# Moving a chain of matrix powers to the start of an eight-core graph network kernel and parking it in DRAM

## The chip, the cores and the metric

The kernel runs on eight cores of one Trainium2 chip. Each core has five engines that follow their own instruction streams and meet at semaphores: TensorE (PE, matmuls), VectorE (DVE), ScalarE (ACT), GpSimd (POOL) and SyncE (SP), which here only issues DMAs. The metric is the device time in microseconds (us) of the slowest of the eight cores; a profile gives for each core the span from its first to its last instruction.

## What is computed

Sixteen graphs of 512 nodes with 128 features pass through four residual layers that share one 512 x 512 matrix `adj`. Each core runs the batch statistics of layer 0 over all sixteen graphs and finishes two of its own. Cut to what matters here:

```python
h = relu(layernorm(x)); x = x + L0(h)   # degree-normed adj, two linear maps with batch norm
h = relu(layernorm(x)); x = x + L1(h)   # two graph convolutions, then LSTMs of lengths 1 to 4
h = relu(layernorm(x)); x = x + L2(h)   # eight Euler steps
h = relu(layernorm(x)); x = x + L3(h)   # three convolutions with adj*adj

# L0: degree of each node
A_norm = A + eye(n)
deg = sum(A_norm, axis=0) + sum(A_norm, axis=1) - diagonal(A_norm)
A_hat = A_norm * rsqrt(deg)[:, None] * rsqrt(deg)[None, :]

# L2: one Euler step, eight times
h = x @ fc_in_w.T + fc_in_b
w_eff = w * clip(d, 0, 1) @ w.T
f = sigmoid(alpha)[:, None] * 0.5 * (adj @ h - h) + h @ w_eff - h + x0
h = h + dt * f
```

## The kernel before, in words

Every engine has its program written out by hand in one function, `graph_stack_kernel`, in blocks that follow each other; order on an engine is program order, and `wait_ge` on a semaphore is the only thing that holds an instruction back. Matrices of the sensitive products are split in a high and a low part, and `products` (lines 54 to 58) issues three matmuls for one product: 56 high x high, 57 and 58 the cross terms.

**Start (lines 326 to 645).** SP loads `adj` in four row tiles, `As[:, t]`, with graph 0 of `x` behind tile 0 and the rest behind tile 3 (lines 333 to 349). PE warms up with 7 matmuls (490), then sums the columns of `adj`: line 497 multiplies each 128 x 128 block (stationary) with 128 columns of ones (moving), so that the sums come out as one value a partition in `bank[u][:, 0:1]`. It fills the wait that follows with 18 transposes (`keep_running`, 486). DVE sums the rows (651), adds row and column sums to `deg` (695), ACT takes the root (577), DVE the reciprocal (702), DVE and ACT scale the rows of `adj` by it (706, 582), PE turns the scaled tiles (506), ACT and DVE make high and low parts (606, 714), and the first aggregation of layer 0 starts (528). The layer norm of graph 0 shares DVE and ACT with this: statistics (656, 663), root (571), `ln_rstd` (678, 680), applied (595). From then on PE goes through `w1` and `agg` for sixteen graphs (542 to 548).

**Middle (952 to 1193).** After layer 0's second linear map (965), PE squares the diffusion matrix P in four tiles `power_tile(2, u)` of 12 matmuls each (893), turns the output of layer 0 (980), and runs layer 1: `aggregate_rows`, L999 (`Wg`), `aggregate` of `G1`, `products` with `Wg1`. Between these stand the steps of a chain, `chain_step` (916): with Q = `wT` scaled by `d` times `w`, step i computes F = `fc_n` x Q^i, R = `fcb_all` x Q^i and Q^(i+1) = Q^i x Q, three fp32 matmuls of 128 columns, two instructions each. `chain_copy` (930, DVE) or `chain_copy_on_act` (938) writes them scaled by a binomial coefficient to `C`. Steps 0 to 7 stand in this part, step 8 (without Q) in the LSTM. The first quarter (`EARLY`) of cube tile 0, `power_tile(3, 0)`, is the last PE work of this block.

**LSTM (1310 to 1569).** `first_step` of both graphs (nine matmuls each), the other three quarters of cube tile 0 (`between(0)`), `second_x_part` (1328), then nine steps with an x part (1357 to 1362) and an h part (1370). `BETWEEN` (1305) puts chain step 8 and cube tile 1 behind step 2 and cube tile 2 behind step 5. POOL builds from the powers of Q the sums for M (1550 to 1562). The last cube tile comes after the LSTM.

SP issues the DMAs of a queue in order; its program waits at 352 for the last graph of layer 0 before it loads the LSTM weights, and at 1622 for the second aggregation.

Of the kernel before, what the change touches and what calls it, by code (L numbers as in the profile page):

```python
# [5 lines left out]
def graph_stack_kernel(nc, d):  # L6
# [42 lines left out]
    assert d["vectors"].shape == (P, NVEC)  # L49
# [16 lines left out]
    with ExitStack() as top:  # L66
# [31 lines left out]
        vec = KEEP.take("vec", [P, NVEC])  # L98
        lstm_bias = KEEP.take("lstm_bias", [P, 4 * SKIPS])
        eps_col = KEEP.take("eps_col", [P, 1])  # L100
        root_col = KEEP.take("root_col", [P, 1])
        stats = KEEP.take("stats", [P, 2, NT, 6])
# [14 lines left out]
        wT = KEEP.take("wT", [P, D])  # L117
        wTd = KEEP.take("wTd", [P, D])
        fc_n = KEEP.take("fc_n", [P, D])
# [21 lines left out]
        PMAT = Region(MAT.end, 2 * MATRIX)  # L141
        PT_raw, PT = PMAT.take_raw2("PT", [P, NT, N])
# [105 lines left out]

        def Q(i):
            return ident[:] if i == 0 else C[:, STEPS + 1 - i, 2]  # L250
# [18 lines left out]
        s_l2w = sem("l2_weights_loaded")  # L269
# [8 lines left out]
        s_col = sem("column_sums_ready")  # L278
# [21 lines left out]
        WARM = (7, 18)  # L300
# [26 lines left out]
        def _(sp):  # L327
# [20 lines left out]
            sp.dma_start(wT[:], d["L2_wT"]).then_inc(s_l2w, 16)  # L348
            sp.dma_start(fc_n[:], d["L2_fc"]).then_inc(s_l2w, 16)
# [7 lines left out]
        def _(pool):  # L357
# [3 lines left out]
            pool.wait_ge(s_const, 3)  # L361
# [6 lines left out]
            def self_loops(t):  # L368
                pool.wait_ge(s_off, t + 1)
                pool.wait_ge(s_row, t + 1)  # L370
                nc.gpsimd.tensor_tensor(diagonal_block(t), diagonal_block(t), ident[:], ALU.add).then_inc(s_loop, 1)

            for t in range(NT):
# [3 lines left out]
                if t > 0:  # L377
                    self_loops(t - 1)
            self_loops(NT - 1)
            half = slice(0, NT // 2)  # L380
            pool.wait_ge(s_xn[0], 1)
            nc.gpsimd.tensor_copy(HN[0][0][:, half], XN[0][:, half]).then_inc(s_half, 1)
            pool.wait_ge(s_half, 1)
            nc.gpsimd.tensor_tensor(HN[0][1][:, half], XN[0][:, half], as_f32(HN[0][0][:, half]), ALU.subtract).then_inc(s_half, 1)
# [98 lines left out]
        def _(pe):  # L483
            def keep_running(n):
                for _ in range(n):
                    nc.tensor.transpose(bank[7][:, 0:P], ident[:], ident[:])
# [4 lines left out]
            for t in range(NT):  # L491
                pe.wait_ge(s_A[t], 16)
                pe.wait_ge(s_off, t + 1)
                for u in range(NT):
                    rows_t = A_offdiag[:, t] if u == t else As[:, t, u * P:(u + 1) * P]

                    last = nc.tensor.matmul(bank[u][:, 0:P], rows_t, ones[:], start=(t == 0), stop=(t == NT - 1))  # L497
                    if t == NT - 1:
                        last.then_inc(s_col, 1)
            pe.wait_ge(s_const, 4)  # L500
            keep_running(WARM[1])
            pe.wait_ge(s_deg, NT)
# [6 lines left out]
            def agg(q, s):  # L509
                pe.wait_ge(s_hn[s], 2 * q + 2)  # L510
                if (s, q) == (0, 1):
                    pe.wait_ge(s_half, 3)
                aggregate(bank[s][:], HN[s], AhT).then_inc(s_agg, 1)

            def w1(q, s):
                b = 2 * q + s
                pe.wait_ge(s_alo, b + 1)
                for h in range(C1):
# [5 lines left out]
            pe.wait_ge(s_half, 2)  # L524
# [5 lines left out]
            agg(0, 1)  # L530
            pe.wait_ge(s_loop, 2 * NT)
# [3 lines left out]
            def alphas_to_all_rows():  # L535
                pe.wait_ge(s_ad, NT)
                for t in range(NT):
# [22 lines left out]
        def _(act):  # L560
            act.dma_start(vec[:], d["vectors"]).then_inc(s_vec, 16)
            act.wait_ge(s_const, 4)
# [10 lines left out]
            def beside_second_graph(tile):  # L573

                if tile == 0:
                    act.wait_ge(s_deg, NT)
                    nc.scalar.activation(dstd[:], deg[:], ACT.Sqrt).then_inc(s_sig, 1)
                elif tile == 1:
                    act.wait_ge(s_deg, NT + 1)
                    for t in range(SCALED_BY_DVE, NT):  # L580
                        act.wait_ge(s_loop, t + 1)
                        nc.scalar.activation(As[:, t], As[:, t], ACT.Identity, scale=dinv[:, t:t + 1]).then_inc(s_rows, 1)

            def ln_apply(s, q):
                if q == 0 and s == 1:
                    beside_second_graph(0)
                act.wait_ge(s_rstd, 2 * group(q, s) + 2)
                if q == 1 and s == 0:
                    act.wait_ge(s_half, 2)
                if q > 0:  # L590
                    act.wait_ge(s_hn[s], 2 * q)
                for t in range(NT):
                    if q == 0 and s == 1 and t == 1:
                        beside_second_graph(t)
# [3 lines left out]

            ln_std(0)
            ln_apply(0, 0)  # L600
            ln_std(1)
            ln_apply(1, 0)
# [5 lines left out]
            for u in range(NT):  # L608
                AhT_hi(u)
            act.wait_ge(s_w, 64)  # L610
# [17 lines left out]
            agg_hi(0, 0)  # L628
            ln_std(group(1))
# [18 lines left out]
        def _(dve):  # L648
# [33 lines left out]

            row_sum(0)
            stats_of(0, 0).then_inc(s_mv, 1)
            row_sum(1)
            aggregated(0)
            row_sum(2)
            ln_rstd(0)
            row_sum(3)
            stats_of(0, 1).then_inc(s_mv, 1)  # L690
            aggregated(1)
            dve.wait_ge(s_row, NT)
            for u in range(NT):
                dve.wait_ge(s_col, u + 1)
# [1405 lines left out]
```

## Time and profile before

| | us |
|---|---|
| three runs, median (lowest, highest) | 290.48 (290.45, 291.98) |
| profiled execution, its own time | 291.35 |
| its span, slowest core (core 7) | 289.0 |
| its span, fastest core (core 6) | 285.8 |
| busy on core 7: PE, DVE, ACT, POOL | 277.1, 199.0, 169.1, 126.6 |

The time of an execution is 2.35 us more than the slowest span. Rows of a timeline give start, duration, engine, line, output and inputs, count, and in brackets the idle time before with what ended it. A 128-column fp32 matmul is two instructions. The duration of a PE row reaches to the modelled end of its last matmul, so that rows overlap; the pace is read from one start to the next.

### The profile page before, as it was taken

How to read it: one execution, taken by the hardware profiler on the slowest of the kernel's cores; microseconds unless marked ns; L12 is line 12 of the kernel's file. 1: busy time of each engine (PE TensorE's matmuls, PEld its weight loads, DVE VectorE, ACT ScalarE, POOL GpSimd, SP SyncE). 2: the span in 40 equal slices, each digit the busy share in tenths (PEclk: the TensorE clock that was granted, in tenths of full speed). 3: DMA queues.
4: the chain of work that ended last, by engine and by line, in shares of the span. 5: the costliest groups of instructions: out<-in, count | busy, mean ns of one | idle time of the engine just before them, and what ended most of it. 6: DMA issues, size and time to landing. Idle time of an engine off the chain costs nothing.

```text
span 289.0 us, 3963 instructions; the slowest of 8 cores (285.8 to 289.0 us)
## 1 busy us (share of the span) xinstructions
PE 277.1 (96%) x1362; PEld 224.7 (78%) x1362; DVE 199.0 (69%) x529; ACT 169.1 (58%) x335; POOL 126.6 (44%) x154
## 2 busy tenths in 40 slices
PE   7599999999999999999999999989999999999996
PEld 6588888888875446788878677778889898888896
DVE  1588898999588998684657566676799766523412
ACT  2476887799847999167248565756844125423330
POOL 1438799889741878717989100050008201000000
PEclk9999999999999999999999999999999999999999
DMA  6999000000150000000040000004000000000002
GB/s 102 316 335 329 24 0 3 0 1 0 41 215 1 0 0 0 3 0 2 0 145 0 0 2 0 0 3 128 0 2 0 0 2 0 0 2 0 0 0 75
DMA packets 4195, 12.53 MB, mean 43 GB/s; under 512 B 592, under 2 KB 2000, under 8 KB 3280
## 3 DMA queue, kind: packets, MB, share of 16 engines
q1 hardware_dynamic: 4032, 12.26, 13.3%
q8 instruction: 11, 0.18, 0.3%
q14 instruction: 8, 0.07, 0.1%
q10 hardware_dynamic: 144, 0.02, 0.1%
HBM read 11.76 MB, written 0.52 MB: 42 GB/s over the span
## 4 chain that ended last, share of the span: by engine, by line
PE 80%; DVE 9%; ACT 6%; issue 3%; DMA 1%; POOL 0%; DVEq 0%; ACTq 0%; POOLq 0%
PE bank L56 19%; PE bank L58 19%; PE bank L57 19%; PE bank L965 7%; PE bank L1370 3%; PE bank L1972 2%; PE bank L497 2%; DMA H<-adj_dram 1%; ACT bank L1413 1%; ACT lstm_gate_g L1413 1%; ACT lstm_tanh L1423 1%; DVE WqT_lo L1801 1%; PE bank L1328 1%; DVE bank L1473 1%; DVE lstm_h L1483 1%
## 5 line engine op out<-in xcount | busy, mean ns | idle before, releaser
L595 ACT ACTIVATE XN<-x_rest,shift,rstd 128x128 f32<-128x128 f32 x56 | 23.1, 487 | 4.4 <-DVE shift L680 4.4
L56 PE MATMUL bank<-AhT_hi,HN_hi 128*128 128x512 f32 x64 | 25.2, 394 | 0.3 <-DVE AhT_lo L714 0.3
L58 PE MATMUL bank<-AhT_hi,HN_lo 128*128 128x512 f32 x64 | 24.9, 390 | 0.0
L57 PE MATMUL bank<-AhT_lo,HN_hi 128*128 128x512 f32 x64 | 24.9, 389 | 0.0
L1029 ACT ACTIVATE Y<-H,bn_shift,bn_scale 128x512 f32<-128x512 f32 x32 | 23.1, 801 | 1.3 <-DVE bn_shift L1086 0.9
L965 PE MATMUL bank<-Y,W2T 128*128 128x512 f32 x48 | 21.5, 594 | 0.1
L626 ACT ACTIVATE H<-bank,vec 128x512 f32<-128x512 f32 x32 | 20.9, 682 | 0.8 <-PE bank L58 0.3
L400 POOL TENSOR_TENSOR HN_lo<-XN,HN_hi 128x512 fp32r<-128x512 f32 (+1 forms) x14 | 17.8, 1270 | 7.1 <-DVE HN_hi L734 7.1
L1413 ACT ACTIVATE bank<-bank,lstm_bias 128x256 f32<-128x256 f32 (+2 forms) x28 | 15.0, 537 | 9.1 <-PE bank L1370 7.7
L727 DVE BATCH_NORM_STATS2 st<-H 128x6 f32<-128x512 f32 x30 | 18.8, 678 | 0.2
L965 PEld LDWEIGHTS bank<-Y,W2T 128*128 128x128 f32 x48 | 9.0, 190 | 10.8 <-issue 7.4
L1370 PE MATMUL bank<-lstm_h,WhhT 128*128 128x256 f32 (+2 forms) x48 | 14.7, 449 | 2.6 <-DVE lstm_h L1483 2.6
L721 DVE TENSOR_TENSOR AG_lo<-bank,AG_hi 128x512 fp32r<-128x512 f32 x16 | 10.9, 684 | 7.4 <-ACT AG_hi L620 7.4
L56 PEld LDWEIGHTS bank<-AhT_hi,HN_hi 128*128 128x128 f32 x64 | 12.0, 188 | 3.3 <-issue 0.6
L1370 PEld LDWEIGHTS bank<-lstm_h,WhhT 128*128 128x128 f32 x48 | 8.7, 189 | 6.9 <-DVE lstm_h L1483 3.8
L58 PEld LDWEIGHTS bank<-AhT_hi,HN_lo 128*128 128x128 f32 x64 | 12.0, 188 | 2.5
L57 PEld LDWEIGHTS bank<-AhT_lo,HN_hi 128*128 128x128 f32 x64 | 12.0, 188 | 2.4
L620 ACT ACTIVATE AG_hi<-bank 128x512 fp32r<-128x512 f32 x16 | 9.4, 590 | 7.3 <-PE bank L58 7.3
L56 PE MATMUL bank<-AG_hi,W1T_hi 128*128 128x512 f32 x32 | 12.7, 396 | 0.1
L58 PE MATMUL bank<-AG_hi,W1T_lo 128*128 128x512 f32 x32 | 12.5, 390 | 0.0
L57 PE MATMUL bank<-AG_lo,W1T_hi 128*128 128x512 f32 x32 | 12.5, 389 | 0.0
L1139 DVE BATCH_NORM_STATS2 st<-bank 128x6 f32<-128x512 f32 x16 | 10.9, 688 | 2.1 <-PE bank L58 1.0
(351 smaller groups left out, 854.2 us busy)
## 6 DMA issues: line engine op xcount, KB each, us to landing
x_rest<-x_dram SPq DMA_DIRECT2D x3, 1024.0 KB, 12.9
H<-adj_dram SPq DMA_DIRECT2D x4, 256.0 KB, 8.5
AT_raw<-adjT_dram SPq DMA_DIRECT2D x1, 1024.0 KB, 17.4
P_raw<-adj_dram SPq DMA_DIRECT2D x1, 1024.0 KB, 20.0
WihT<-L_WihT_dram SPq DMA_DIRECT2D x1, 1024.0 KB, 5.4
WqT_raw<-adjT_dram SPq DMA_DIRECT2D x1, 1024.0 KB, 4.8
WhhT<-L_WhhT_dram SPq DMA_DIRECT2D x1, 768.0 KB, 6.8
X<-x_dram SPq DMA_DIRECT2D x2, 256.0 KB, 7.3
```

Of the source, the lines that this page charges most:

```text
L56: nc.tensor.matmul(out, w[0], m[0], start=first, stop=False)
L57: nc.tensor.matmul(out, w[0], m[1], start=False, stop=False)
L58: return nc.tensor.matmul(out, w[1], m[0], start=False, stop=last)
L400: nc.gpsimd.tensor_tensor(HN[s][1][:, ts], XN[s][:, ts], as_f32(HN[s][0][:, ts]), ALU.subtract).then_inc(s_hn[s], 1)
L595: last = nc.scalar.activation(XN[s][:, t], xin(2 * q + s)[:, t], ACT.Relu, bias=shift[:, s, t:t + 1], scale=rstd[:, s, t:t + 1])
L626: nc.scalar.activation(H1[:, h, b], bank[2 + 2 * s + h][:], ACT.Identity, bias=col("b1", h)).then_inc(s_h1, 1)
L721: nc.vector.tensor_tensor(AG[s][1][:], bank[s][:], as_f32(AG[s][0][:]), ALU.subtract).then_inc(s_alo, 1)
L727: last = nc.vector.bn_stats(st1[:, h, b], H1[:, h, b])
L965: last = nc.tensor.matmul(w2_bank(b)[:], W2T[:, h], Y1[b % 4][:, h], start=(h == 0), stop=(h == C1 - 1))
L1029: nc.scalar.activation(Y1[b % 4][:, h], H1[:, h, b], ACT.Relu, bias=bn_shift[:, h:h + 1], scale=bn_scale[:, h:h + 1]).then_inc(s_y, 1)
L1370: nc.tensor.matmul(bank[st.banks + g][:, 0:st.cols], WhhT[:, st.p - 2, g * P:(g + 1) * P], h_step[:, 0:st.cols], start=False, stop=True).t ...
L1413: nc.scalar.activation(to, place, ACT.Tanh if g == G_ else ACT.Sigmoid, bias=lstm_bias[:, 4 * (p - 1) + g:4 * (p - 1) + g + 1]).then_inc(s ...
```

## The change

- `wT` and `fc_n` come with `vectors` in one load from ACT's queue (24 KB become 152 KB) instead of two loads of 64 KB at the end of SP's list.
- Column sums: `ones[:, 0:1]` is stationary and the rows of `adj` move, 512 columns a tile, so that the sums come out as one row on one partition. ACT copies this row to SBUF, PE turns it with four matmuls of one row and one column, and DVE adds it to the row sums in one instruction. The row sum of tile 3 goes from DVE to ACT.
- The chain is done at the start: Q, Q^2, Q^3 and Q^4, Q^5 to Q^8 in four PE steps (`powers_of_Q`) with DVE copies, three of them ahead of the column sums of tile 1; then F and R for all powers in four matmuls of 512 columns and two of 128 (`Q_times`), two of the wide ones behind the turned sums, one behind the turned tiles of `adj`, one behind the second aggregation. ACT and DVE copy them to `C0`, which lies where P transposed comes later. SP stores `C0` to DRAM (1.77 MB); the POOL instructions that write P transposed wait for it. SP loads it back to `C` in the middle of layer 0's second linear map, and DVE scales F and R in seven instructions during layer 1.
- DVE makes the statistics and the root of graph 0's norm before the row sums of tiles 1 and 2. POOL splits all of graph 0, where DVE did half.
- PE waits for all constants before it warms up, and the 18 transposes are gone.
- The chain steps in layer 1 and the LSTM are gone. Square tile 2 has its first quarter ahead of the wait for the last batch statistics, square tile 3 is done in one piece, cube tile 0 stands in pieces between the parts of layer 1, cube tile 1 in `between(0)`, cube tile 2 behind step 2, nothing behind step 5.

The core of the diff (the copies on DVE and ACT are as told above):

```diff
@@ PE, start
-            pe.wait_ge(s_const, 1)
-            for _ in range(WARM[0]):
+            pe.wait_ge(s_const, 5)
+            for _ in range(WARM):
                 nc.tensor.matmul(bank[7][:, 0:P], ones[:], ones[:], start=True, stop=True)
-                for u in range(NT):
-                    rows_t = A_offdiag[:, t] if u == t else As[:, t, u * P:(u + 1) * P]
-                    last = nc.tensor.matmul(bank[u][:, 0:P], rows_t, ones[:], start=(t == 0), stop=(t == NT - 1))
-            keep_running(WARM[1])
+                parts = [(t * P, (t + 1) * P, A_offdiag[:, t])]
...
+                for k, (a, b, rows_t) in enumerate(parts):
+                    last = nc.tensor.matmul(bank[0][0:1, a:b], ones[:, 0:1], rows_t, start=(t == 0 and k == 0),
+                                            stop=(t == NT - 1), skip_group_check=True)
+            column_sums(0)
+            for n in range(3):
+                powers_of_Q(n)
+            for t in range(1, NT):
+                last = column_sums(t)
+            last.then_inc(s_crow, 1)
+            powers_of_Q(3)
+            pe.wait_ge(s_sig, 3)
+            for u in range(NT):
+                last = nc.tensor.matmul(bank[1][:, u:u + 1], XN[1][0:1, u], ones[0:1, 0:1], start=True, stop=True)
+            last.then_inc(s_crow, 1)
+            Q_times(fc_n, bank[7][:], C0[:, 5:STEPS + 1, 2]).then_inc(s_chain, 1)
+            Q_times(fcb_all[:], bank[6][:], C0[:, 5:STEPS + 1, 2]).then_inc(s_chain, 1)
+            pe.wait_ge(s_Q, 4)
+            Q_times(fc_n, bank[5][:, 0:D], ident[:])
+            Q_times(fcb_all[:], bank[5][:, D:2 * D], ident[:]).then_inc(s_chain, 1)
...
+            Q_times(fc_n, bank[4][:], C0[:, 1:5, 2]).then_inc(s_chain, 1)
             pe.wait_ge(s_hn[0], 2)
...
             agg(0, 1)
+            pe.wait_ge(s_FR, 1)
+            Q_times(fcb_all[:], bank[7][:], C0[:, 1:5, 2]).then_inc(s_chain, 1)
@@ ACT, start
             ln_apply(0, 0)
+            act.wait_ge(s_A[NT - 1], 16)
+            nc.scalar.activation(XN[1][:].rearrange("p t f -> p (t f)"), As[:, NT - 1], ACT.Copy,
+                                 accum_out=rowsum[:, NT - 1:NT]).then_inc(s_sig, 1)
+            act.wait_ge(s_crow, 1)
+            act.wait_ge(s_sig, 2)
+            nc.scalar.activation(XN[1][0:1].rearrange("p t f -> p (t f)"), bank[0][0:1, :], ACT.Copy).then_inc(s_sig, 1)
             ln_std(1)
@@ POOL and SP
+                pool.wait_ge(s_ck, 16)
                 nc.gpsimd.tensor_tensor(PT_raw[:, t], AT_raw[:, t], alpha_all[:], ALU.mult).then_inc(s_P, 1)
+            sp.dma_start(chain_kept, C0[:]).then_inc(s_ck, 16)
+            sp.wait_ge(s_y, y_count(6, 1))
+            sp.dma_start(C[:], chain_kept).then_inc(s_ck, 16)
@@ PE, layer 1
             power_tile(2, 1, bank[POW_BANK[1]][:])
+            pe.wait_ge(s_pwlo, 1)
+            power_tile(2, 2, bank[POW_BANK[2]][:], range(0, 1))
             pe.wait_ge(s_o, B)
-            chain(0)
...
-            power_tile(2, 2, bank[POW_BANK[2]][:])
-            chain(1)
+            power_tile(2, 2, bank[POW_BANK[2]][:], range(1, NT))
             pe.wait_ge(s_pwc, 1)
-            power_tile(2, 3, bank[POW_BANK[3]][:], range(0, 2))
+            power_tile(2, 3, bank[POW_BANK[3]][:])
             aggregate_rows(pe, bank[0][:], 0, 0, AT).then_inc(s_a1, 1)
-            chain(2)
             aggregate_rows(pe, bank[1][:], 0, 1, AT).then_inc(s_a1, 1)
...
-                if s == 0:
-                    chain(3)
-            power_tile(2, 3, bank[POW_BANK[3]][:], range(2, NT))
-            chain(4)
+            pe.wait_ge(s_pwplo, 1)
+            power_tile(3, 0, bank[FIRST_CUBE_BANK][:], range(0, 2))
...
-                chain(5 + s)
...
+                if s == 0:
+                    pe.wait_ge(s_pwplo, len(BY_POOL))
+                    power_tile(3, 0, bank[FIRST_CUBE_BANK][:], range(2, 3))
-            chain_step(pe, 7, bank[LATE_CHAIN_BANK])
-            power_tile(3, 0, bank[FIRST_CUBE_BANK][:], range(EARLY))
+            power_tile(3, 0, bank[FIRST_CUBE_BANK][:], range(3, NT))
@@ LSTM
-        BETWEEN = {0: ((CUBE, 0, FIRST_CUBE_BANK),), 2: ((CHAIN, 8, 7), (CUBE, 1, 5)),
-                   5: ((CUBE, 2, 1),)}
+        CUBE_AFTER = {0: (1, 5), 2: (2, 5)}
```

## Rows read from the trace of the kernel before

**Rows 1.** Spans of the cores: core, span, mean granted clock.
```profile
core 6: 285.8 us, clock 1.000
core 7: 289.0 us, clock 1.000
```

**Rows 2.** Timeline of PE on core 7, the start.
```profile
10.57 0.77 PE L497 MATMUL bank<-ones,H 128*128 128x128 f32 x2 [3.05 <-POOL A_offdiag L375]
...
15.40 0.63 PE L497 MATMUL bank<-ones,A_offdiag 128*128 128x128 f32 x2
15.82 2.38 PE L486 MATMUL bank<-ident 128*128 128x128 f32 x18
...
20.55 0.47 PE L56 MATMUL bank<-AhT_hi,HN_hi 128*128 128x512 f32 x1 [0.35 <-DVE AhT_lo L714]
```

**Rows 3.** Timeline of PE on core 6, the start and the second x part.
```profile
7.53 1.92 PE L497 MATMUL bank<-ones,H 128*128 128x128 f32 x8
...
11.15 1.06 PE L497 MATMUL bank<-ones,H 128*128 128x128 f32 x8
...
17.27 0.47 PE L56 MATMUL bank<-AhT_hi,HN_hi 128*128 128x512 f32 x1 [0.35 <-DVE AhT_lo L714]
...
152.42 2.88 PE L1328 MATMUL bank<-H,WihT 128*128 128x256 f32 x12
```

**Rows 4.** Stretches of core 2: us, busy time and count by engine, PEclk, DMA share, GB/s.
```profile
4.90:8.20 3.30, 1.13 (x8) 0.97 (x8) 1.56 (x5) 2.24 (x3) 0.29 (x1) 1.00 0.90 172
8.30:15.00 6.70, 5.00 (x23) 5.03 (x24) 3.85 (x19) 2.87 (x8) 3.69 (x9) 0.51 1.04 338
```

**Rows 5.** Timeline of DVE on core 7, the start.
```profile
7.00 0.88 DVE L656 BATCH_NORM_STATS2 stats<-X 128x6 f32<-128x128 f32 x4 [1.30 <-DMA X<-x_dram]
10.10 0.69 DVE L651 TENSOR_REDUCE rowsum<-H 128x1 f32<-128x512 f32 x1 [2.23 <-DMA H<-adj_dram]
...
16.84 1.28 DVE L706 TENSOR_SCALAR H<-H,dinv 128x512 f32<-128x512 f32 x3
```

**Rows 6.** Groups by line on core 7, 0 to 30 us: busy, mean ns, idle before.
```profile
L533 PE MATMUL bank<-rowsum_diag,ones 128*128 128x128 f32 x8 | 1.1, 274 | 0.0
...
L620 ACT ACTIVATE AG_hi<-bank 128x512 fp32r<-128x512 f32 x2 | 1.2, 584 | 1.4 <-PE bank L58 1.4
```

**Rows 7.** Timeline of PE on core 7, end of layer 0: pace of 512 columns.
```profile
109.86 1.88 PE L965 MATMUL bank<-Y,W2T 128*128 128x512 f32 x4
...
111.81 0.40 PE L57 MATMUL bank<-Y_lo,W_parts_hi 128*128 128x512 f32 x1
```

**Rows 8.** Stretches of core 7 (columns as in rows 4).
```profile
36.00:46.00 10.00, 10.00 (x49) 8.39 (x48) 8.53 (x38) 9.19 (x21) 9.82 (x14) 1.00 0.01 2
...
119.00:155.00 36.00, 35.87 (x191) 29.98 (x190) 22.24 (x64) 19.46 (x39) 24.69 (x37) 1.00 0.09 30
```

**Rows 9.** Timeline of POOL on core 7.
```profile
43.92 2.55 POOL L425 TENSOR_TENSOR PT_raw<-AT_raw,alpha_all 128x512 f32<-128x512 f32 x2
```

**Rows 10.** Timeline of PE on core 7, layer 1 and LSTM.
```profile
126.72 0.38 PE L922 MATMUL bank<-chain,fc_n 128*128 128x128 f32 x2
...
127.61 0.40 PE L57 MATMUL bank<-PT_lo,P_hi 128*128 128x512 f32 x1
...
147.25 0.50 PE L56 MATMUL bank<-AG_hi,Wg_hi 128*128 128x512 f32 x1
...
149.44 0.47 PE L56 MATMUL bank<-lstm_x_hi,Wih_parts_hi 128*128 128x512 f32 x1
...
155.70 2.88 PE L1328 MATMUL bank<-H,WihT 128*128 128x256 f32 x12
```

**Rows 11.** Timeline of DVE on core 7, LSTM behind step 2.
```profile
167.51 0.38 DVE L1510 CAST HN_hi<-H 128x340 fp32r<-128x340 f32 x1
```

**Rows 12.** Timeline of ACT on core 7, LSTM behind step 5.
```profile
182.74 0.58 ACT L904 ACTIVATE P3T_hi<-bank 128x512 fp32r<-128x512 f32 x1
183.33 0.45 ACT L1413 ACTIVATE bank<-bank,lstm_bias 128x256 f32<-128x256 f32 x1
```

More of the change, by code:

```diff
@@ L101, in graph_stack_kernel @@
         root_col = KEEP.take("root_col", [P, 1])
+        warm_col = KEEP.take("warm_col", [P, 1])
         stats = KEEP.take("stats", [P, 2, NT, 6])
@@ new lines, in Q_times @@
+            def Q_times(w, out, qs):
+                return nc.tensor.matmul(out, w, qs, start=True, stop=True)
+            column_sums(0)
[8 more added lines that the diff above has]
+                last = nc.tensor.matmul(bank[1][:, u:u + 1], XN[1][0:1, u], ones[0:1, 0:1], start=True, stop=True)
@@ L560, in _ @@
         def _(act):
-            act.dma_start(vec[:], d["vectors"]).then_inc(s_vec, 16)
-            act.wait_ge(s_const, 4)
+            act.dma_start(small[:], d["vectors"]).then_inc(s_vec, 16)
+            act.wait_ge(s_const, 5)
+            nc.scalar.activation(warm_col[:], eps_col[:], ACT.Sigmoid)
             act.wait_ge(s_vec, 16)
@@ L609, in _, with F_or_R @@
                 AhT_hi(u)
+            def F_or_R(part, out):
+                return nc.scalar.activation(C0[:, 4:STEPS, part], out[:].rearrange("p (i d) -> p i d", i=4), ACT.Copy)
+            act.wait_ge(s_chain, 5)
+            F_or_R(0, bank[7]).then_inc(s_FR, 1)
+            act.wait_ge(s_chain, 6)
+            F_or_R(1, bank[6]).then_inc(s_FR, 1)
             act.wait_ge(s_w, 64)
@@ L693, in _ @@
-            for u in range(NT):
-                dve.wait_ge(s_col, u + 1)
-                nc.vector.scalar_tensor_tensor(out=deg[:, u:u + 1], in0=rowsum[:, u:u + 1], scalar=1.0, in1=bank[u][:, 0:1],
-                                               op0=ALU.add, op1=ALU.add).then_inc(s_deg, 1)
-            half = slice(NT // 2, NT)
-            dve.wait_ge(s_xn[0], 1)
-            nc.vector.tensor_copy(HN[0][0][:, half], XN[0][:, half]).then_inc(s_hn[0], 1)
+            Q_copied(3)
+            dve.wait_ge(s_row, NT - 1)
@@ L1302, in bias_term @@
                                            in1=R_of[:, 0] if k == 0 else bias_w[:, t], op0=ALU.mult, op1=ALU.add).then_inc(s_b, 1)
-        CHAIN, CUBE = "chain", "cube"
-        BETWEEN = {0: ((CUBE, 0, FIRST_CUBE_BANK),), 2: ((CHAIN, 8, 7), (CUBE, 1, 5)),
-                   5: ((CUBE, 2, 1),)}
+        CUBE_AFTER = {0: (1, 5), 2: (2, 5)}
         LAST_CUBE = bank[3]
-        PLACE = {(what, which): bank[place] for jobs in BETWEEN.values() for what, which, place in jobs}
+        CUBE_PLACE = {which: bank[place] for which, place in CUBE_AFTER.values()}
         @block.tensor
@@ L1425, in cube_hi @@
             def cube_hi(n):
-                for what, which, _ in BETWEEN.get(n, ()):
-                    if what == CUBE:
-                        power_hi(act, 3, which, PLACE[what, which][:])
+                if n in CUBE_AFTER:
+                    which, place = CUBE_AFTER[n]
+                    power_hi(act, 3, which, bank[place][:])
             def input_hi(n):
```

264 lines of the change are left out of this document (124 added, 140 removed).

## The prediction

> **What bounds the kernel now.** The spans come first [rows 1]: the fastest core needs 3.2 us less than the slowest. The timelines of PE at the start say where this arises. On core 7 the first aggregation starts at 20.55, on core 6 at 17.27 [rows 2, 3]; the second x part of the LSTM starts at 155.70 and 152.42 [rows 10, 3]. Both distances are 135.15 us, so a delay at the start passes through to the LSTM in full, because PE has no gap in between: it is busy for all of 36 to 46 us, and 35.87 of the 36 us from 119 to 155 [rows 8]. So the stretch to about 155 us is a sum of PE work behind a start chain; whatever PE gains or loses there counts, whatever DVE, ACT and POOL gain or lose counts only where PE then waits.
>
> The start chain on core 7 is: tile 1 of `adj` arrives at 10.1 [rows 5], PE sums the columns from 10.57 until 16.03 (15.40 + 0.63), DVE and ACT make the root, and DVE begins to scale at 16.84; transposes follow, and the aggregation from 20.55 [rows 2, 5]. The column sums run at the lower of PE's two levels, 1.2 GHz: core 2 shows the granted clock 0.51 for its own, at the same pace [rows 4]. On core 7, 24 instructions took (15.82 - 10.57) = 5.25, or 0.21 each; at 2.4 GHz the same form takes 0.11: chain step 1 has six of them and one matmul of 0.23 between 126.72 and 127.61 [rows 10]. A 512-column one takes 0.43 there: four and one of 0.23 between 109.86 and 111.81 [rows 7]. The LSTM is another kind of stretch, in which PE waits for the recurrence.
>
> **The change, part by part.** Behind each step stands what it does to the start of the second x part (155.70).
>
> *Until the column sums end.* Streaming is 512 columns a tile as before, so three tiles stay 3 x 8 x 0.21 = 5.1 at the lower level. PE's rows allow no saving from the one-column stationary, since 512 columns in one instruction cost 0.43, four times the 0.11 of 128. By the Trainium skill, TensorE: Matmul & The Clock Gate, section Back-to-back issue gap, weight load and matmul together set the spacing, and loading fewer columns should then help. The rows just named disagree, and the sum goes by them. In front of tile 1's sums PE's queue now holds three steps of Q. They start behind the statistics of graph 0 (7.00 to 7.9 on DVE [rows 5]) and go back and forth with DVE copies: PE 0.43, 0.43 and 0.85 at the lower level, two copies of some 0.3, 0.4 for the aggregate between them, and four hand-overs of 0.1 to 0.2, about 3 us: done near 10.2. Core 7 waits for tile 1 until then anyway, so there it is covered by the load. The load itself grows by 0.13 MB in ACT's queue, at 338 GB/s [rows 4] 0.4 us. A core with its tiles early has no cover: core 6 begins tile 1's sums near 8.8 (six of the eight instructions of its row at 7.53 belong to tile 0 [rows 3]), and would wait until about 11. I take +0.5 for the slowest core; the ends are -2.6 (clock raised, below) and +1.5.
>
> *From the column sums to the scaled rows.* Before, 0.8 us (16.03 to 16.84). Now a chain: ACT copies the row from PSUM, 0.6 (a 512-column copy is 0.58 [rows 6]; that it has one partition makes no row shorter). Meanwhile PE does Q^5 to Q^8, 0.86. Then PE turns the row: eight instructions with 128-column weight loads, between 8 x 0.06 and 8 x 0.11, I take 0.9 as the nearest row is L533 [rows 6]; hand-over 0.2; DVE addition, ACT root, DVE reciprocal as before, 0.8. Together 0.05 + 0.86 + 0.9 + 0.8 = 2.6: **+1.8**.
>
> *PE behind that.* Two wide and two small `Q_times` (4 x 0.43 + 4 x 0.11 = 2.15) fit in the time in which DVE makes and applies the root (0.8 + 1.28 [rows 5] = 2.1): nothing, and if the turn is faster, still nothing. One wide `Q_times` (0.86) stands between the transposes and the aggregation, where only 0.35 was idle [rows 2]: **+0.5**. One stands behind the second aggregation, where PE has no gap: **+0.86**. The copies (ACT 0.6 + 0.6 + 0.4, DVE 2 x 0.7) lie beside PE; ACT's idle 1.4 before L620 [rows 6] takes its three, and PE's own delay gives DVE room. Without this cover they would cost up to 1.4. The 18 transposes cost nothing and their going gives nothing, since PE waited behind them. The store of `C0` is issued near 32 us into a queue that is empty then (0.01 of the DMA share from 36 us [rows 8]), 1.77 MB or 5 to 9 us, before POOL first writes there (43.92 [rows 9]): nothing. It stands in SP's list ahead of the LSTM weights, which wait for the last graph anyway. The load back has 30 us.
>
> Start: +0.5 + 1.8 + 0.5 + 0.86 = **+3.7**.
>
> *Layer 1.* Out of PE's list go chain steps 1 to 7, 7 x 0.66 = 4.6 (step 0 lies in the wait for batch norm). In come three quarters of cube tile 0, nine matmuls, 2.05. Before `first_step` this is 2.5; from it I take off 0.3, because ACT gets the copy of square tile 3 (0.6) and so reaches the first aggregate later, and because PE waits for the low part of `AG2` as it did (147.25 [rows 10]). **-2.2** at 149.44. Behind the two first steps stands cube tile 1 with 12 matmuls where nine stood: +0.68. **-1.5** at the second x part. DVE's seven scalings, some 2 us, lie beside the two aggregations of `G1`, where DVE had nothing but chain copies.
>
> *LSTM.* Chain step 8 and a cube tile behind step 5 leave PE. Behind step 2 the next x part waits for DVE's 167.51 + 0.38 [rows 11], not for PE. Behind step 5 ACT's copy of the cube tile ends at 183.32, and the gate that follows at 183.33 [rows 12] also waited for PE's x part, which came at the same time. **0**, at best -0.5 (that copy, 0.58).
>
> **Sum** for the profiled execution: 291.35 + 3.7 - 1.5 = 293.5. Its start was an unfavourable one: its time is 0.9 above the median of the runs, 290.48. In a usual execution tiles come earlier, the Q steps are less covered, and more than 0.5 is lost there: I take 1.0, so 290.5 + 4.2 - 1.5 = 293.2, and between the two views **293.0**.
>
> **The rivals.** (a) *The clock comes up early.* More PE work lies between 2 and 10 us, so the column sums could run at 2.4 GHz on all cores: 24 x 0.21 becomes 24 x 0.11, -2.6. 291.35 + 3.2 - 2.6 - 1.5 = 290.5, the same as before. For it: core 6 had its last eight instructions at the higher level (1.06 us for the row at 11.15 [rows 3]), since its PE never paused after 7. Against it: core 2 stood at the higher level, was busy 1.13 of 3.3 us, and fell [rows 4]; the Q steps at that level keep PE no busier, and it takes only one core of eight. By the Trainium skill, TensorE: Matmul & The Clock Gate, Part 1, the throttled state is the default and activity releases it; the trace agrees with that, and would so allow either. (b) *PE binds the LSTM too*, so that all that leaves its list counts: nine chain steps are 5.8, and no start chain longer than 3.2: 290.5 + 3.2 - 5.8 = 287.9 to 288.8 with the 0.9 above, **faster**. It decides behind step 2: PE would have to be later there than DVE's 167.89. Rows 11 speak against it. (c) *A core with late first tile*: there the Q steps start late and its column sums with them, by up to 1.5 more, 294.5 to 295. Since the slowest core counts and eight draw, this is not rare. (d) *The store is late* and POOL waits: it would have to end after 43.92, and each us beyond costs at most one; I give it no more than a part of the rest.
>
> **How the numbers follow.** A measurement of this kernel tells about 0.5% from no change, 1.45 us. Forecast 0.47, (c) 0.18, (a) 0.2, (b) 0.1, the rest 0.05. The range 290.2 to 295.2 leaves out (b) and the lower half of (a). Slower by over 0.5% (above 291.9): forecast and (c) and a little of the rest less their lower ends, 0.63; within 0.5%: 0.25; faster 0.12. The forecast's own range is 291.5 to 294.2.
>
> **What would show it.** Right: on the slowest core, 2.4 to 2.8 us from the last column sum to the first scaled row; the first aggregation 2.5 to 4 us later than before on the median core; first LSTM step 0.5 to 2 us later; nothing gained after the second x part. Wrong: column-sum instructions at 2.4 GHz on every core; the first aggregation before 20 us on the slowest; gaps of PE between 30 and 85 us; a distance from second x part to end that shrinks by over 0.5.

## The result, and the profile after

The changed kernel takes 295.47 us (median of four runs, 294.6 to 295.95) against 290.81 for the kernel before on the same chip: ratio 1.015, 95% interval 1.011 to 1.019. The forecast was slower at 293.0, range to 295.2. The sign is right; the loss, 4.7, is nearly twice the 2.5 forecast and lies just above the range. Put on the 290.48 from which the forecast started, the ratio 1.015 gives 294.8, inside it. A further execution, 330.2 with one die at a granted clock of 0.81 to 0.87, was in a slower state that executions of the kernel before and of e4 show too, and such ones are left out here and in all ratios below.

The profiled execution took 294.6; its span is 292.1 on the slowest cores. The spans of the cores (core, span, mean granted clock), to be held against [rows 1]:

```profile
core 0: 289.0 us, clock 0.988
core 1: 292.1 us, clock 0.982
...
core 5: 292.1 us, clock 0.982
...
core 7: 292.0 us, clock 1.000
```

The timeline of PE on core 7 at the start, the counterpart of [rows 2]:

```profile
7.35 0.58 PE L513 MATMUL bank<-A_offdiag,ones 128*1 128x128 f32 x2 [2.11 <-POOL A_offdiag L391]
...
9.15 0.80 PE L521 MATMUL bank<-small,wTd 128*128 128x128 f32 x2
10.33 0.80 PE L523 MATMUL bank<-chain_first 128*128 128x128 f32 x2 [0.38 <-DVE chain_first L752]
11.51 1.22 PE L525 MATMUL bank<-chain_first 128*128 128x256 f32 x2 [0.38 <-DVE chain_first L752]
12.66 0.59 PE L513 MATMUL bank<-A_offdiag,ones 128*1 128x128 f32 x2
...
14.32 0.63 PE L513 MATMUL bank<-A_offdiag,ones 128*1 128x128 f32 x2
...
16.03 0.63 PE L513 MATMUL bank<-A_offdiag,ones 128*1 128x128 f32 x2
16.45 1.05 PE L513 MATMUL bank<-H,ones 128*1 128x384 f32 x2
17.43 1.13 PE L527 MATMUL bank<-chain_first 128*128 128x512 f32 x2
18.49 1.05 PE L542 MATMUL bank<-ones,XN 1*128 1x1 f32 x8
```

The three Q steps (L521, L523, L525) fill 9.15 to 12.66, and tile 1's sums (12.66) stand behind them. A tile takes 1.71 (14.32 to 16.03). The kernel before has exactly that at the lower level: ten instructions, each 128 columns, between 13.27 and 15.40 [rows 2], so eight of them, a tile, in 1.70. PE on core 7 before:

```profile
13.27 0.64 PE L497 MATMUL bank<-ones,A_offdiag 128*128 128x128 f32 x2
```

Fewer columns of weights bought nothing. The forecast went by the rows, and they held. It had set them against the Trainium skill, TensorE: Matmul & The Clock Gate, section Back-to-back issue gap, and what it took from there, that loading fewer columns should help, this trace does not bear out: 1.71 beside 1.70. Core 0 ran this start at the higher level throughout:

```profile
6.51 0.38 PE L513 MATMUL bank<-A_offdiag,ones 128*1 128x128 f32 x2 [1.26 <-POOL A_offdiag L391]
...
9.83 0.38 PE L513 MATMUL bank<-A_offdiag,ones 128*1 128x128 f32 x2
10.05 0.81 PE L513 MATMUL bank<-H,ones 128*1 128x128 f32 x4
10.70 0.38 PE L513 MATMUL bank<-A_offdiag,ones 128*1 128x128 f32 x2
```

There a tile takes 0.87 and the sums end at 12.60, 4.9 earlier than on core 7. Of this 0.84 is its earlier first tile (6.51 and 7.35); the rest is the clock of the start.

DVE's timeline on core 1 shows the first scaling (L786) at 19.78, 2.81 behind the column sums' end at 16.97; before it was 0.80:

```profile
18.06 0.69 DVE L752 COPY chain_first<-bank 128x512 f32<-128x512 f32 x1 [1.84 <-PE bank L527]
19.13 0.16 DVE L779 SCALAR_TENSOR_TENSOR deg<-rowsum,bank 128x4 f32<-128x4 f32 x1 [0.38 <-PE bank L542]
...
19.78 1.28 DVE L786 TENSOR_SCALAR H<-H,dinv 128x512 f32<-128x512 f32 x3
```

Every core can be cut at the same events: the end of the last column-sum row, the first scaled row, the first aggregation product, the first LSTM step, the second x part, the end. The first product is timed by the start of the second one less its own 0.23, since the row of the first reaches back into the work before it. Means of the eight cores, or the value where all agree within 0.1:

| stretch | before | after | forecast |
|---|---|---|---|
| start to end of column sums, mean / slowest | 14.5 / 16.03 | 16.2 / 17.50 | +0.5 |
| to first scaled row | 0.80 (core 6: 1.12) | 2.81 | +1.8 |
| to first aggregation product | 3.79 | 4.06 | +0.5 |
| to first LSTM step | 128.84 | 127.45 | +0.86 - 2.2 |
| to second x part | 6.25 | 6.93 | +0.68 |
| to the end | 133.30 to 133.49 | 133.29 to 135.16 | 0 |

The first two and the last are what has to be explained; the last had been given a zero. The LSTM on core 1 behind step 5, timeline of PE:

```profile
179.30 2.55 PE L1384 MATMUL bank<-lstm_h,WhhT 128*128 128x340 f32 x8 [0.39 <-DVE lstm_h L1492]
184.69 0.36 PE L1371 MATMUL bank<-lstm_x_hi,Wih_parts_hi 128*128 128x256 f32 x1 [2.84 <-DVE lstm_x_hi L1516]
184.88 0.28 PE L1372 MATMUL bank<-lstm_x_hi,Wih_parts_lo 128*128 128x256 f32 x1
...
186.03 0.42 PE L1372 MATMUL bank<-HN_hi,Wih_parts_lo 128*128 128x256 f32 x1
...
188.38 2.32 PE L1384 MATMUL bank<-lstm_h,WhhT 128*128 128x256 f32 x8
```

and its stretches (columns as in rows 4), core 1:

```profile
180.00:183.00 3.00, 1.85 (x7) 0.93 (x5) 2.24 (x7) 2.10 (x5) 0.00 (x0) 1.00 0.00 0
183.00:186.00 3.00, 1.31 (x10) 1.34 (x11) 2.22 (x4) 1.35 (x3) 0.00 (x0) 0.97 0.00 0
186.00:189.00 3.00, 3.00 (x15) 2.91 (x14) 1.47 (x3) 1.96 (x5) 0.00 (x0) 0.50 0.00 0
```

Where the cube tile stood, PE now idles 2.84 us, and then the same x-part matmul takes 0.42 in place of 0.28: the granted clock has gone to 0.50. PE becomes the one that LSTM step 6 waits for, and the stretch is 0.5 to 0.7 longer on cores 1, 2, 5 and 6 and 1.8 later on core 0, which falls sooner and stays down from 180 to 186. Cores 3, 4 and 7 don't fall, although PE works about as little there (core 3) or less (core 7): 1.47 and 0.78 of 3.00 from 183 to 186. The kernel before shows no fall there on any core; there the cube tile starts in this place and the x part keeps 0.28, PE on core 7:

```profile
178.97 0.65 PE L56 MATMUL bank<-P2T_hi,P_hi 128*128 128x512 f32 x1
...
182.42 0.28 PE L1358 MATMUL bank<-lstm_x_hi,Wih_parts_lo 128*128 128x256 f32 x1
```

The store of 1.7 MB and its load back are where they were expected, hidden (from issue to landing 5.8 and 7.1 us, page of the changed kernel; on core 7 the store is issued at 34.54, and POOL first writes there at 48.65):

```profile
chain_kept<-chain_first SPq DMA_DIRECT2D x1, 1728.0 KB, 5.8
chain<-chain_kept SPq DMA_DIRECT2D x1, 1728.0 KB, 7.1
```

### The profile page after: what moved, and what is told of

Same layout as the page of the kernel before. It is cut to its first block, busy times and chain, and to the rows that moved or that the text cites. A ratio compares the mean times of both kernels' runs of the same rounds, so it can differ in the third digit from the quotient of the medians.

```text
span 292.1 us, 3850 instructions; the slowest of 8 cores (289.0 to 292.1 us)
## 1 busy us (share of the span) xinstructions
PE 276.6 (95%) x1308; PEld 217.4 (74%) x1308; DVE 197.1 (67%) x523; ACT 170.3 (58%) x338; POOL 127.2 (44%) x155
## 4 chain that ended last, share of the span: by engine, by line
PE 77%; DVE 11%; ACT 8%; DMA 2%; issue 1%; POOL 0%; DVEq 0%
PE bank L56 18%; PE bank L58 17%; PE bank L57 17%; PE bank L1009 7%; PE bank L1384 3%; DMA H<-adj_dram 2%; PE bank L1980 2%; PE bank L513 2%; PE bank L531 1%; ACT lstm_gate_g L1422 1%; ACT lstm_tanh L1432 1%; ACT bank L1422 1%; DVE WqT_lo L1809 1%; DVE bank L1482 1%; PE bank L1371 1%
## 5 line engine op out<-in xcount | busy, mean ns | idle before, releaser
L688 ACT ACTIVATE H<-bank,small 128x512 f32<-128x512 f32 x32 | 21.0, 683 | 0.8 <-PE bank L58 0.3
L415 POOL TENSOR_TENSOR HN_lo<-XN,HN_hi 128x512 fp32r<-128x512 f32 (+1 forms) x14 | 17.8, 1268 | 8.3 <-DVE HN_hi L814 8.3
L56 PE MATMUL bank<-AG_hi,W1T_hi 128*128 128x512 f32 x32 | 12.6, 395 | 0.1
## 6 DMA issues: line engine op xcount, KB each, us to landing
AT_raw<-adjT_dram SPq DMA_DIRECT2D x1, 1024.0 KB, 16.2
```

Source lines behind the costliest of these rows:

```text
L56: nc.tensor.matmul(out, w[0], m[0], start=first, stop=False)
L415: nc.gpsimd.tensor_tensor(HN[s][1][:, ts], XN[s][:, ts], as_f32(HN[s][0][:, ts]), ALU.subtract).then_inc(s_hn[s], 1)
L688: nc.scalar.activation(H1[:, h, b], bank[2 + 2 * s + h][:], ACT.Identity, bias=col("b1", h)).then_inc(s_h1, 1)
```

## The experiments

Theory after the result: two losses that the forecast did not have, (1) tile 1's sums wait for three Q steps, at the lower clock, and (2) the clock falls behind LSTM step 5. Rivals: late loads (they turn out to have a part, see the next section), and a fall that has nothing to do with the removed work. Every core of every profile is one draw of the start; eight of them with their mean say more than the slowest one.

**e1: filler behind step 5.** Extra work that nobody reads.

```
@@ between(n), changed kernel
                     power_tile(3, which, bank[place][:])
+                if n == 5:
+                    for m in range(NT):
+                        products(bank[1][:], (Pn[0][:, m, 0:P], Pn[1][:, m, 0:P]), (P2T[0][:, m], P2T[1][:, m]), m == 0, m == NT - 1)
```

> The changed kernel with 12 matmuls behind LSTM step 5 that nobody reads (12 x 0.43 = 5.2 us of TensorE work, in the place of the cube tile that the change took from there); the whole result is still computed. Theory A: the granted clock falls from 1.00 to 0.50 between 180 and 190 on cores 0, 1, 2, 5 and 6 because TensorE runs out of filler behind step 5. Then no core shows a clock under 0.95 there, and from the second x part to the end all cores take 133.3 (changed kernel: 135.16, 133.93, 133.97, 133.29, 133.29, 133.88, 133.84, 133.31), so the slowest core gains 0.6: ratio to the kernel before 1.013. Rival B: the fall comes from something else (power, the neighbouring core) and stays; the stretch stays at 133.3 to 135.2 and the time does not move. Rival C: the added work itself delays the steps: the stretch rises over 133.5 on all cores.

Measured: 294.47, ratio 1.0122 (1.0088 to 1.0157). From the second x part to the end 133.2 to 133.5 on all eight cores; granted clock 1.000 on all. PE on core 1:

```profile
182.18 0.65 PE L56 MATMUL bank<-P2T_hi,P_hi 128*128 128x512 f32 x1
...
184.98 0.39 PE L58 MATMUL bank<-P2T_hi,P_lo 128*128 128x512 f32 x1
185.44 0.36 PE L1371 MATMUL bank<-lstm_x_hi,Wih_parts_hi 128*128 128x256 f32 x1
...
186.71 0.28 PE L1372 MATMUL bank<-HN_hi,Wih_parts_lo 128*128 128x256 f32 x1
...
188.81 1.99 PE L1384 MATMUL bank<-lstm_h,WhhT 128*128 128x256 f32 x8 [0.62 <-DVE lstm_h L1495]
```

The x part stays at 0.28. The twelve matmuls run at 0.23 each, from 182.18 to 185.37, not the 5.2 us of the expectation, which priced them at the 0.43 of plain fp32; they cost nothing. Over all profiles of the changed kernel and its variants: without this filler (after, e2, e3) 16 of 24 core records end 0.5 to 1.9 late, with it (e1, e5, e6) none of 24. Theory A stands; B and C are out. The intervals of the ratios, 1.015 and 1.0122, overlap, so a gain in the kernel's time is not itself shown; the stretch is.

**e2: the old column sums in the changed kernel.**

```
-                for k, (a, b, rows_t) in enumerate(parts):
-                    last = nc.tensor.matmul(bank[0][0:1, a:b], ones[:, 0:1], rows_t, ...
+                for u in range(NT):
+                    rows_t = A_offdiag[:, t] if u == t else As[:, t, u * P:(u + 1) * P]
+                    last = nc.tensor.matmul(bank[u][:, 0:P], rows_t, ones[:], start=(t == 0), stop=(t == NT - 1))
...
-            Q_copied(3)            # ahead of the degree
+            Q_copied(3)            # behind the scaled rows
```

> The changed kernel with the column sums of the kernel before: blocks of the adjacency as the stationary operand, four additions on VectorE straight from PSUM, no row copy, no turn; the last copy of Q powers moved behind the scaling. Theory: from the end of the column sums to the first scaled row 0.8 in place of 2.81 on every core; but the transposes still wait for the last powers of Q, so the first aggregation product starts only 0.8 to 1.5 earlier behind the column sums; in all -1 us, ratio to the kernel before 1.012. Rival A: the whole 2.0 is given back at the first product, ratio 1.009. Rival B: sixteen blocks of weights at the half clock push the end of the column sums back by over 1 (T mean 16.3 becomes 17.5), and the gain is nil, ratio 1.015.

Measured: 294.13, ratio 1.0112 (1.0065 to 1.0159). From the column sums to the first scaled row 0.67 on seven cores (core 4: 2.22), from there to the first product 5.09 in place of 4.06: together 5.76 against 6.87, so 1.1 of the 2.1 comes back, as the theory had it; the ratio's interval overlaps that of the change, so the stretch shows it and the time does not. The rest goes to the transposes' wait for the last powers of Q. The end of the column sums, 16.3 in the mean, is that of the change (16.2), and a tile at the lower level takes 1.71 here too (14.75 to 16.46 on core 2): rival B is out, and the old and new sums cost PE the same. The cut above leaves out DVE's side, four additions straight from PSUM.

**e3: Q steps between the column sums.**

```
-            column_sums(0)
-            for n in range(3):
-                powers_of_Q(n)
-            for t in range(1, NT):
+            for t in range(NT):
                 last = column_sums(t)
+                if t < NT - 1:
+                    powers_of_Q(t)
```

> The changed kernel with TensorE's start in another order: column sums of tile 0, Q powers step 0, column sums of tile 1, step 1, tile 2, step 2, tile 3, step 3 (the change has all three steps ahead of tile 1), and VectorE's copies spread to fit. Theory: the column sums end late (mean 16.3, slowest 17.5 against 14.5 and 16.03 before) because tiles 1 and 2 stand in the queue behind three Q steps with a round trip to VectorE each. Then T falls to 15.0 mean and 16.2 on the slowest core, -1.3, but the last Q step now ends later than T by some 1 to 2, which takes part of it back: ratio to the kernel before 1.010 to 1.013. Rival: the lateness is that of the adjacency tiles' own loading or of the half clock alone; then T stays within 0.3 of 16.3 and the time does not move.

DVE's copies and row sums are put in the matching order. Measured: 294.08, ratio 1.0110 (1.0078 to 1.0143). The end of the column sums comes at 15.6 in the mean, but on the slowest core still at 17.77. With cores spread from 13.3 to 17.8, a mean of eight is uncertain by about 0.5 (an estimate from that spread), and the ratio's interval overlaps that of the change: a gain isn't shown. Partly a miss. Core 1 of this run shows why:

```profile
10.84 0.59 PE L513 MATMUL bank<-A_offdiag,ones 128*1 128x128 f32 x2 [1.93 <-POOL A_offdiag L391]
...
12.64 0.80 PE L523 MATMUL bank<-chain_first 128*128 128x128 f32 x2
13.36 0.58 PE L513 MATMUL bank<-A_offdiag,ones 128*1 128x128 f32 x2
...
15.16 1.22 PE L525 MATMUL bank<-chain_first 128*128 128x256 f32 x2
16.31 0.58 PE L513 MATMUL bank<-A_offdiag,ones 128*1 128x128 f32 x2
```

With tile 1 this late (10.84), nothing of the Q steps is covered: they stand between the tiles at 0.7 and 1.2 each, and a tile plus step takes 2.5 to 2.95. The order doesn't help the core that sets the time: from 10.84 on PE has no pause there, and at the lower level tiles and steps together fill it until 17.77.

**e4: the kernel before with filler at its start.** The full result, with 12 in place of 7 matmuls at the very start and 8 transposes behind tile 0's sums.

```
-        WARM = (7, 18)
+        WARM = (12, 18)
...
+                if t == 0:
+                    pe.wait_ge(s_const, 4)
+                    keep_running(8)
```

> The kernel before, with 12 in place of 7 filler transposes ahead of the first column sums and 8 more behind those of tile 0 (nobody reads them). Theory: the granted clock at the start is 0.50 from about 8.2 because TensorE does little work before, and the column sums of tiles 1 to 3 and the filler behind them run at 0.21 in place of 0.11 per instruction; with more filler it stays at or comes up to 1.00 by tile 2, and the column sums end at 13 in place of 14.5 mean, 16.03 slowest: -2 us on the slowest core, ratio 0.993. Rival A: the clock stays at 0.50 whatever TensorE does there; then the filler of 8 x 0.21 delays tile 1 by up to 1.7 and the time rises by 0 to 1.5. Rival B: the clock comes up but the end of the column sums is set by the arrival of tile 3: no change.

Measured: 289.75, ratio 0.9968 (0.9943 to 0.9993). Core 0 from tile 0's sums on, timeline of PE:

```profile
7.69 1.04 PE L486 MATMUL bank<-ident 128*128 128x128 f32 x8
...
9.01 1.06 PE L497 MATMUL bank<-ones,H 128*128 128x128 f32 x8
9.90 0.39 PE L497 MATMUL bank<-ones,A_offdiag 128*128 128x128 f32 x2
```

From tile 1 on the level is the higher one on seven of eight cores: 0.11 an instruction instead of 0.21. The column sums end at 12.6 in the mean, 1.9 earlier. Of this 0.7 is lost again: DVE is still at its statistics, so the first scaled row comes 1.5 to 1.8 behind the column sums and no longer 0.80. The eighth core is the slowest. Its first tile came at 8.13, PE idled 2.19 before it, and the rows behind it came down to the lower level until about 12:

```profile
8.13 0.46 PE L497 MATMUL bank<-ones,A_offdiag 128*128 128x128 f32 x2 [2.19 <-POOL A_offdiag L375]
8.43 1.33 PE L497 MATMUL bank<-ones,H 128*128 128x128 f32 x6
9.55 1.91 PE L486 MATMUL bank<-ident 128*128 128x128 f32 x8
```

**e5: the change with filler at the start and in the LSTM.**

```
-        WARM = 7
+        WARM = 14
...
             column_sums(0)
+            for _ in range(4):
+                nc.tensor.transpose(bank[7][:, 0:P], ident[:], ident[:])
...
(and e1's lines behind step 5)
```

> The changed kernel with the 12 matmuls behind LSTM step 5 of the earlier run, and filler at the start too: 14 in place of 7 matmuls ahead of the first column sums and 4 transposes behind those of tile 0, read by nobody; the order and the column sums are the change's own. Theory: the other part of the loss is that the column sums and the Q steps in one queue run at the half clock. With filler the granted clock is 1.00 there, tile sums take 1.05 in place of 2.1, and the end of the column sums comes at 13.5 mean and 15.0 on the slowest core, where the changed kernel had 16.3 and 17.5: -2.5, ratio to the kernel before 1.003. Rival: the clock falls there in spite of the filler, because a matmul with one output column leaves TensorE little to do: no change beside 1.012. Second rival: the clock is up but the round trips to VectorE bound the chain of Q: the end comes only 1 earlier, ratio 1.008.

Measured: 293.32, ratio 1.0078 (1.0061 to 1.0095). The column sums end at 14.7 in the mean, 1.5 earlier than in the changed kernel. Tile 1's sums begin 3.72 behind tile 0's on core 1, where they began 5.31 behind at the lower level (core 7 of the changed kernel). From tile 0's first sum to the end of the sums seven cores take 6.5, where seven cores of the changed kernel took 8.8 to 10.4: cause (1), by its size. The slowest core kept 17.06. On it a Q step waited for DVE's copy, which stood behind the statistics of graph 0 and so behind the load of `x`, and the later sums (15.37: the last tile) went at the lower level again. DVE, then PE, on core 5:

```profile
10.00 0.87 DVE L722 BATCH_NORM_STATS2 stats<-X 128x6 f32<-128x128 f32 x4 [2.13 <-DMA X<-x_dram]
```

```profile
8.83 0.39 PE L521 MATMUL bank<-small,wTd 128*128 128x128 f32 x2
11.12 0.49 PE L523 MATMUL bank<-chain_first 128*128 128x128 f32 x2 [1.91 <-DVE chain_first L754]
...
15.37 0.63 PE L513 MATMUL bank<-A_offdiag,ones 128*1 128x128 f32 x2
```

So the time lies between theory (1.003) and rival (1.012), at the second rival's figure. That rival is right in part: the mean gained 1.5 and not 2.8, for PE still idles 0.38 for DVE twice in the Q steps, and tile 0's sums begin at 7.8 in the mean (7.3 after), on four cores only when the filler ahead is done. The rest is the one core of eight that fell back.

**e6: all four mends together**, namely e1, e2 and e3 with e5's filler at the start.

```
                 last = column_sums(t)
+                if t == 0:
+                    for _ in range(4):
+                        nc.tensor.transpose(bank[7][:, 0:P], ident[:], ident[:])
                 if t < NT - 1:
                     powers_of_Q(t)
```

> The changed kernel with all four mends: filler behind step 5, filler at the start, Q steps between the column sums, column sums by blocks as before. If the single causes add up: end of the column sums 13.0 mean and 14.5 on the slowest core; from there to the first aggregation product 5.8 (as with the old column sums alone) or less at the full clock; then 127.45, 6.93 and 133.25 as in the changed kernel, so 14.5 + 5.8 + 127.45 + 6.93 + 133.25 = 287.9 span on the slowest core, some 290.4 in time, ratio 0.998 to the kernel before and no better than the kernel before with filler alone (289.75). Rival: the parts overlap (the old sums' saving is eaten by the wait for the last powers of Q), span 289 and ratio 1.002.

Measured: 293.56, ratio 1.0089 (1.0064 to 1.0115). A miss. The column sums end at 13.3 in the mean and 13.8 on the slowest core, even better than expected; but the first product follows 7.6 to 10.2 later. PE on core 3:

```profile
14.80 1.02 PE L528 MATMUL bank<-chain_first,fcb_all 128*128 128x512 f32 x2
18.58 0.49 PE L528 MATMUL bank<-ident,small 128*128 128x128 f32 x2 [2.75 <-DVE chain_first L744]
...
19.13 3.54 PE L547 MATMUL bank<-ident,H 128*128 128x128 f32 x16
```

Two things add up. The first scaled row comes 2.5 to 3.4 behind the column sums, in place of e2's 0.67, since DVE is still at its row sums and statistics, as in e4. And the copy of the last powers, which e2 had put behind the scaled rows, leaves PE idle for 1.9 to 2.75; behind that, on cores 2, 3, 5 and 7, the sixteen transposes take 3.1 to 3.5 in place of 1.9. In the kernel before, the 18 filler transposes stand in exactly this gap.

**e7: the new column sums alone in the kernel before.** No powers of Q, no store. ACT copies the row and DVE adds it in one instruction, as in the change (not in the cut).

```
+                for k, (a, b, rows_t) in enumerate(parts):
+                    last = nc.tensor.matmul(bank[0][0:1, a:b], ones[:, 0:1], rows_t, ...
...
+            pe.wait_ge(s_sig, 2)
+            for u in range(NT):
+                last = nc.tensor.matmul(bank[1][:, u:u + 1], XN[1][0:1, u], ones[0:1, 0:1], start=True, stop=True)
+            last.then_inc(s_col, 1)
```

> The kernel before with one part of the change alone: the column sums through one column of ones, as one row, copied by ScalarE and turned by TensorE, one addition for the degree. No powers of Q, no store. Theory: from the end of the column sums to the first scaled row 2.8 in place of 0.80, and from the scaled rows on as before: +2.0 on every core; the end of the column sums itself moves by -0.5 to +0.3. Ratio 1.005 to 1.008. Rival A: fewer instructions (5 to 6 passes of a tile in place of 16 blocks) let the column sums end 1 earlier or more, so the part is worth nothing either way: ratio 1.000 to 1.003. Rival B: the 18 fillers now stand behind the turn and delay the transposes by another 1: ratio 1.010.

Measured: 292.69, ratio 1.0042 (1.0025 to 1.0058). DVE on core 1, where the column sums end at 15.78:

```profile
18.47 1.28 DVE L714 TENSOR_SCALAR H<-H,dinv 128x512 f32<-128x512 f32 x3
```

From column sums to the first scaled row 2.69 to 2.78, to the first product 3.79 and all later stretches as before: +1.9 on every core. The column sums end at 14.3 mean and 15.8 slowest, 0.25 earlier than before. This part alone costs some 1.2 us of the whole time, between theory and rival A. The end of the sums moved little, so it is the row's copy and turn that cost. The run is also the other half of cause (1): with the same sums and no Q steps between them they end at 14.3, with Q steps and the larger load at 16.2.

**e8: more filler in the kernel before**, 16 in place of e4's 12.

```
-        WARM = (12, 18)
+        WARM = (16, 18)
```

> The kernel before with 16 in place of 7 filler matmuls at the start, and the 8 transposes behind the column sums of tile 0. With 12 of them the one core that saw no adjacency tile until 8.1 idled 2.19 and fell to 0.50 between 8.8 and 12, and was the slowest (end of column sums 14.46). Theory: 16 cover to 7.6 and keep the clock at 1.00 on all eight cores; the slowest core's end of the column sums comes at 13.5, -0.5 to -1 against the version with 12: ratio 0.994. Rival: the filler now delays tile 0 on the early cores by 0.9, and those become the slowest or nothing moves: ratio 0.997.

Measured: 289.89, ratio 0.9958 (0.9939 to 0.9978). Seven cores end the column sums at 12.1 to 13.1. The eighth waited 2.73 for tile 1 behind all filler, ran tiles 1 and 2 at the lower level and ended at 15.38. The expected gain over e4 is not there: the idle gap only moved from before tile 0 to before tile 1. It is as good as e4, and both beat the kernel before by 0.3 to 0.4%, the best found here.

## Why the prediction missed the size

**Until the column sums end: the step that failed most.** The text has the Q steps "done near 10.2" and so covered by the load on the slowest core, +0.5. The copies and hand-overs were sized nearly right (three steps in 3.5 us for "about 3"). Wrong was where they begin. They stand in PE's queue behind tile 0's sums, themselves 1.8 long at the lower level, and these began at 7.35 on core 7 where the core read for the forecast began at 5.48. 7.35 + 1.8 + 3.5 = 12.66, while tile 1 had been ready since 8.9 (POOL's row at 8.59 and its 0.29). On the slowest core this made +1.5, on the mean +1.7; e5 shows how much of it is the clock (3.72 for 5.31). Rival (c), a late first tile, is what came. Its 0.18 should have been the forecast, because core 7 of the kernel before was slow by a late tile 1 with an early tile 0, which is the one draw in which the Q steps are free. The rival of late loads has a part in this. Tile 0's row on POOL, which waits for the load, stands at 6.9 in the mean and not 5.8, and the profiles of the variants tell this from chance: over the 32 core records with the old load (before, e4, e7, e8) it stands at 6.0 in the mean and on 15 of them below 5.5; over the 48 with the larger one (after, e1, e2, e3, e5, e6) at 6.8 and on none below 5.5. So the first tile comes some 0.7 later with the change, and with the Q steps directly behind it the whole queue does. The forecast had 0.4 for the load, from its bytes, and no more than +0.5 for the whole step. That the 152 KB ahead are the reason is the likely reading; no run takes them out alone.

**From the column sums to the scaled rows**: +2.0 for +1.8, shown by e2 and by e7 in opposite directions. **PE behind that**: +0.27 for +0.5 at the first product. **Layer 1**: -1.4 net for -1.34, and **cube tile 1** +0.68 to the hundredth. **The store**: free, as argued.

**LSTM: "0, at best -0.5" failed in sign on most cores.** The forecast looked for who waits for the removed work and found nobody. It named no second use of that work: it kept the granted clock up. Here five cores lost 0.5 to 1.9, shown by e1. For the kernel's time this counts only where such a core is the slowest. In the profiled execution cores 1 and 5 (292.1) would have been at 291.5 without the fall, but core 7, which didn't fall, needs 292.0, so it cost 0.1; in e3 nothing, in e2 about 1.9 (core 2, 293.7). The text had used rows 4, where core 2 fell after being busy for 1.13 of 3.3 us, for the start only. By the same reasoning "the 18 transposes cost nothing and their going gives nothing" was safe only because Q products took their place; e6 shows the price when they don't, 1.6 to 1.7 on four cores.

**The sum.** The forecast for a profiled execution was 293.5, measured 294.6. Core 1: +0.4 from the column sums beyond the forecast, +0.2 from the row turn, -0.2 at the first product, +0.6 from the LSTM clock, 0.15 outside the span: +1.1. Core 7, 0.1 behind it and with no fall: +1.0 from the column sums, 0.25 outside the span, row turn and first product as on core 1. So the start alone makes the miss of this execution, and the LSTM's fall is not needed for it. The median is another 0.9 above the profiled execution (their longest spans are 293.1 to 293.5). The forecast had gone the other way and called the typical start kinder to the slowest core. Which core fell in those executions isn't recorded, so how the 0.9 divides between start and LSTM is open. Two slips in the working moved little: 24 x (0.21 - 0.11) in rival (a) is 2.4 and not 2.6, and core 7's 5.25 for 24 instructions is 0.22 each.

**The rivals.** (a) was real on one core (core 0, 12.60) but the time is that of the slowest, as the text argued. (b) is out: from the second x part to the end every core takes 133.2 or more (133.3 to 133.5 before). (d) is out: on core 7 the store lands some 8 us before POOL writes there.

**Not tried**: the change's layer 1 with the filled start of the kernel before. Layer 1 and cube tile 1 give -0.7 together, so such a version could be worth up to 0.7 against e8, if the powers of Q could be made without touching the start.

## What to carry to other kernels

Work on TensorE that nobody waits for may still be what holds the clock. Before it is moved or removed, look at what is left for TensorE there, and price the following rows at the lower level too. Work put into a queue ahead of an arrival is covered only for the cores on which that arrival is late and everything before it is early: cost it on several cores, starting from the row in front of it, not from the row that is waited for. And on eight cores a mend that helps seven is worth much less than its mean: e4 ended the column sums 1.9 earlier in the mean and took 0.9 off the time. Read the eighth.

## What the runs showed of the hardware that was not expected

The clock fell in the middle of the kernel, after an idle gap of 2.84 us in a stretch with PE busy 1.31 of 3.00, and in 16 of 24 core records, not in all: cores with the same load differ. At the start of e4 core 3 idled 2.19 and fell, and cores 1, 2 and 7 idled 2.07 to 2.31 ahead of tile 1 and kept the higher level. Once down, core 1 stayed down while PE was busy without a break (3.00 of 3.00 from 186 to 189); at 190.66 its x-part matmuls took 0.28 again. What decides between such cores isn't settled.

The granted clock of a row is not to be trusted alone. Core 7 of the changed kernel reads 1.00 for the whole start:

```profile
10.00:12.00 2.00, 1.29 (x3) 1.00 (x4) 1.10 (x8) 0.53 (x2) 0.10 (x1) 1.00 1.09 347
```

while its tiles take 1.71, the pace of cores that read 0.50; the same holds of cores 7 and 0 before. The duration of a known instruction is the better witness. The Trainium skill, TensorE: Matmul & The Clock Gate, Part 1, warns of single clock events in a trace; this case agrees, with 1.00 beside a halved pace.
